# Attention: the causal mask added by the vector engine in the scores' bank, in place of a mask matmul

### Which function is being tuned?

```python
x = x + 0.5 * ffn(layernorm(x))        # mixture of 8 experts, top 2; x is (4, 1024, 256) f32
x = x + attention(layernorm(x))
x = x + 0.5 * ffn(layernorm(x))

def attention(x):                      # b=4, t=1024, 16 heads of 128, 4 groups
    Q = x @ WQ.T + bQ
    K, V = tile(x @ WK.T + bK), tile(x @ WV.T + bV)
    scores = einsum('btd,bsd->bts', Q, K)          # one score matrix over all heads
    scores = where(causal, -inf, scores)
    attn = softmax(scores) / sqrt(128)
    return einsum('bts,bsd->btd', attn, V) @ proj
```

### What does the change do?

The mask matmul and its bf16 identity are gone; the last score matmul closes the accumulation. The vector engine adds the 128x128 bf16 mask to the diagonal block in place, waits for that write, and takes the maximum as before.

```diff
@@ -322,8 +322,7 @@
                             sp.dma_start(ident[:, :], load["ident"]).then_inc(id_in, 16)
 
                         sp.wait_ge(x_in, 16 * (c + 1))
-                    for n in ("ident_b", "mask_b"):
-                        sp.dma_start(consts[n][:, :], load[n]).then_inc(att_in, 16)
+                    sp.dma_start(consts["mask_b"][:, :], load["mask_b"]).then_inc(att_in, 16)
                     for n in ("wq", "wk", "wv", "proj", "bq", "bk", "bv"):
                         sp.dma_start(load["attn"][n][0], load["attn"][n][1]).then_inc(att_in, 16)
                     sp.wait_ge(wlow, UP_READY)
...
@@ -357,7 +356,7 @@
             prep.token_weights(pool, CHUNKS - 1, wb_made)
             if load is not None:
 
-                pool.wait_ge(att_in, 16 * 9)
+                pool.wait_ge(att_in, 16 * 8)
                 for i, total in enumerate((load["attn"]["wq"][0], load["attn"]["proj"][0])):
                     flat = total.rearrange("p g d -> p (g d)")
                     pool.wait_ge(rep_in[i], 16 * (R - 1))
...
@@ -824,7 +823,7 @@
         prep_banks = [prep_bank, before_ps(STEPS - 2)]
 
         stats_made, stats_done, rstd_done, xn_done = (sem(n) for n in ("stats_made", "stats_done", "rstd_done", "xn_done"))
-        pstep = sem("pstep")
+        pstep, mask_done = sem("pstep"), sem("mask_done")
         t_made, xt_hi_done, xt_lo_done = sem("t_made"), sem("xt_hi_done"), sem("xt_lo_done")
         y_made, y_hi_done, y_lo_done = sem("y_made"), sem("y_hi_done"), sem("y_lo_done")
         v_made, shift_done, v_f_done = sem("v_made"), sem("shift_done"), sem("v_f_done")
...
@@ -977,6 +976,9 @@
 
                 i = g % QT
                 dve.wait_ge(s_made, g + 1)
+                own = s_ps[g % 2][:, i * P:(i + 1) * P]
+                nc.vector.tensor_tensor(own, own, consts["mask_b"][:, :], ALU.add).then_inc(mask_done, 1)
+                dve.wait_ge(mask_done, g + 1)
                 nc.vector.tensor_reduce(neg_max[:, g % 2:g % 2 + 1], s_ps[g % 2][:, 0:(i + 1) * P], AX.X, ALU.max,
                                         negate=True).then_inc(max_done, 1)
 
...
@@ -1123,10 +1125,8 @@
                     pairs = [(a[:, g // 2 % 2, k, here], t[:, four, k, 0:width])
                              for a, t in split_terms(yt_hi, yt_lo, xt_hi, xt_lo) for k in range(KD)]
                     for m, (q, keys) in enumerate(pairs):
-                        nc.tensor.matmul(s_ps[g % 2][:, c0:c0 + width], q, keys, start=m == 0, stop=False,
-                                         skip_group_check=True)
-                last = nc.tensor.matmul(s_ps[g % 2][:, n - P:n], consts["ident_b"][:, :], consts["mask_b"][:, :],
-                                        start=False, stop=True, skip_group_check=True)
+                        last = nc.tensor.matmul(s_ps[g % 2][:, c0:c0 + width], q, keys, start=m == 0,
+                                                stop=m == len(pairs) - 1)
                 last.then_inc(s_made, 1)
 
             def prob_transposes(g):
```

More of the change, by code:

```diff
@@ L647, in _ @@
             if fold is not None:
-                pe.wait_ge(att_in, 16 * 9)
+                pe.wait_ge(att_in, 16 * 8)
                 pe.wait_ge(folded, 3 * (R - 1) + 1)
@@ L1199, in build @@
             "eps": sb("eps", [P, CT]),
-            "ident_b": sb("ident_b", [P, P], BF16), "mask_b": sb("mask_b", [P, P], BF16),
+            "mask_b": sb("mask_b", [P, P], BF16),
         }
@@ L1227, in build @@
             "iota": a["iota"], "ident": a["ident"],
-            "ident_b": a["ident_b"], "mask_b": a["mask_b"],
+            "mask_b": a["mask_b"],
         }
@@ L1269 @@
         "bk": g["L0_attn_bK"].reshape(NG, P).T, "bv": g["L0_attn_bV"].reshape(NG, P).T,
-        "ident_b": np.eye(P, dtype=np.float32).astype(bf16),
         "mask_b": np.triu(np.full((P, P), MASKED, np.float32), 1).astype(bf16),
```

### What did one profiled run look like?

One profiled execution on the slowest core, in us unless ns is written; L12 is line 12 of the kernel. 1 busy time (PEld: TensorE's weight loads), 2 busy tenths in 40 slices (PEclk: granted clock), 3 DMA queues, 4 the chain that ended last, 5 costly groups with the idle time before them and its releaser, 6 DMA issues. The chain is left out here.

```text
span 675.0 us, 11436 instructions
## 1 busy us (share of the span) xinstructions
PE 648.6 (96%) x4032; PEld 560.8 (83%) x4032; DVE 453.3 (67%) x1294; ACT 238.6 (35%) x513; POOL 111.1 (16%) x187
## 2 busy tenths in 40 slices
PE   3999999999998997999999999989999999999998
PEld 2778978889787897899998997877888878888787
DVE  5786766766657446877777768757675666756553
ACT  3433242332423223444444444433233332333321
POOL 2111010110105403312223212101010110101100
PEclk9999999999999999999999999999999999999999
DMA  7470000000002000000000000000000000000001
GB/s 240 155 222 2 1 0 0 0 0 0 0 0 72 24 1 0 2 1 1 1 1 1 1 1 1 1 1 1 32 1 32 0 31 31 0 32 0 32 1 64
DMA packets 16456, 16.67 MB, mean 25 GB/s; under 512 B 1696, under 2 KB 15904, under 8 KB 16416
## 3 DMA queue, kind: packets, MB, share of 16 engines
q1 hardware_dynamic: 14640, 13.78, 6.4%
q10 hardware_dynamic: 1776, 2.38, 1.0%
HBM read 11.96 MB, written 4.19 MB: 24 GB/s over the span
## 5 line engine op out<-in xcount | busy, mean ns | idle before, releaser
L466 DVE TENSOR_TENSOR moe_gu<-moe_sg,s 128x512 f32<-128x512 f32 x96 | 65.7, 685 | 89.8 <-PE s L566 50.7
L566 PE MATMUL s<-xt_hi,gu_hi 128*128 128x512 f32 x384 | 124.7, 406 | 0.8 <-PEq L776 0.8
L566 PE MATMUL s<-xt_lo,gu_hi 128*128 128x512 f32 x384 | 121.0, 396 | 0.0
L566 PE MATMUL s<-xt_hi,gu_lo 128*128 128x512 f32 x384 | 120.9, 396 | 0.0
L401 ACT ACTIVATE moe_h_hi<-moe_hid 128x512 fp32r<-128x512 f32 x96 | 60.7, 632 | 159.7 <-DVE moe_hid L472 158.8
L590 PE MATMUL q<-dn_hi,moe_h_hi 128*128 128x256 f32 x384 | 109.6, 285 | 1.4 <-DVE moe_h_lo L477 1.2
L590 PE MATMUL q<-dn_hi,moe_h_lo 128*128 128x256 f32 x384 | 107.3, 279 | 0.0
L590 PE MATMUL q<-dn_lo,moe_h_hi 128*128 128x256 f32 x384 | 107.1, 279 | 0.0
L566 PEld LDWEIGHTS s<-xt_lo,gu_hi 128*128 128x128 f32 x384 | 72.3, 188 | 17.7
L566 PEld LDWEIGHTS s<-xt_hi,gu_lo 128*128 128x128 f32 x384 | 72.3, 188 | 17.7
L566 PEld LDWEIGHTS s<-xt_hi,gu_hi 128*128 128x128 f32 x384 | 68.9, 189 | 16.5 <-issue 1.3
(11 more groups left out here) (140 smaller groups left out, 1068.4 us busy)
## 6 DMA issues: line engine op xcount, KB each, us to landing
x<-in_x SPq DMA_DIRECT2D x8, 512.0 KB, 3.6
out<-x SPq DMA_DIRECT2D x7, 512.0 KB, 2.9
moe_raw_gu<-in_wq SPq DMA_DIRECT2D x3, 512.0 KB, 7.6
moe_raw_gu<-in_proj SPq DMA_DIRECT2D x3, 512.0 KB, 5.0
moe_raw_gu<-in_w_gate ACTq DMA_DIRECT2D x2, 384.0 KB, 4.9
moe_raw_gu<-in_w_up ACTq DMA_DIRECT2D x2, 384.0 KB, 6.3
moe_raw_dn<-in_w_down ACTq DMA_DIRECT2D x1, 768.0 KB, 9.3
wq<-in_wq SPq DMA_DIRECT2D x1, 512.0 KB, 3.9
```

The lines of the kernel that those rows point to most:

```text
L466: nc.vector.tensor_tensor(gu[:, fb % 2, :], sg[:, fb % 2, :], up_ps[fb % 2], ALU.mult).then_inc(gu_done, 1)
L566: last = nc.tensor.matmul(out, w[a][:, k, block_of], b[:, par, k, :], start=i == 0, stop=i == len(terms) - 1)
```

### How fast was the old version?

| what | value |
|---|---|
| time, median of 3 runs | 678.63 us (677.39 to 681.45) |
| the profiled execution's own time | 676.83 us |
| its span | 675.0 us |
| busy over the span: PE, PEld, DVE, ACT, POOL | 648.6, 560.8, 453.3, 238.6, 111.1 us |
| busy from 262 to 440 us (178 us): PE, PEld, DVE, ACT | 174.33, 159.76, 135.93, 79.75 us |
| mask matmuls (L1128) | 32, 230 ns each; weight load 96 ns |
| score matmul of 512 columns (L1126) | 391 to 421 ns |
| row maximum (L980) | 32, 279 to 1225 ns |
| granted TensorE clock from 262 to 440 us | 1.00 |

### What was expected?

TensorE was taken to set the pace in attention, with almost no slack where the chain through exp returns and the vector engine nearly a second bound. About +1.2 us a batch, 4 to 5 in all, set at +4, gave 682.6 us (677.0 to 687.0).

### Faster or slower?

The edit cost 0.95% of the run time.

| | before | after |
|---|---|---|
| time, median of 16 runs each | 677.29 us (676.1 to 681.65) | 683.23 us (681.6 to 687.66) |
| ratio after to before | | 1.0095, 95% interval 1.0079 to 1.0112 |
| the profiled execution's own time, its span | 676.83, 675.0 us | 683.15, 681.3 us |

The change made the kernel slower by 0.95% by the ratio (0.8 to 1.1%), and by 5.9 us between the medians. 682.6 us had been forecast, within 1%; the interval reaches over 1%, so the class was a near thing.

The account below looks back on a forecast made before the run.

Parts of the forecast that it names:

- That the chain has almost no slack: Scores through maximum, bias and exp to the transposes: slack none with 256 keys, about 0.17 us with 1024, little for 384 to 896.
- That the vector engine itself is late: Steps of 384 to 896 keys: little slack estimated there too, partly because the vector engine runs late; no size given.
- The size of the add: Vector engine's 128x128 add out of the scores' bank: as large as the 280 ns subtraction, plus some 0.04 us for the wait.
- That exp comes 0.25 us later: Net of the added add and the slightly earlier scores, exp comes 0.25 us later against TensorE's own order.
- What each step pays: Per batch: 128 keys gains 0.13 us, 256 to 768 lose 0.2 to 0.3 each, 896 and 1024 about 0.1 each.
- 0.13 us saved a step, 4 us in all: TensorE without the 32 mask matmuls: values matmuls start 0.13 us sooner a step, 4 us in all if nothing else waits.
- The last subtraction: Whole kernel: the summed loss of 4 to 5 us was estimated as +4, allowing for what was overlooked.
- The other side: Slack in long steps and schedule is larger than read, TensorE stays the bound, 4 us of mask matmuls come back: 675.5 us.

### Why was the prediction right?

The main cause of the outcome: the add (0.30 us, with its wait 0.33 us) stands on the chain from the scores to exp to the transposes of the probabilities, and TensorE had almost no slack at the end of that chain before the change; after it, TensorE waits there in seven of eight steps. Put on the chain beside the mask matmul, the add alone cost 7.3 us (1.80 us a batch, four batches); taking the mask matmuls away alone gave 1.5 us between the medians and 2.2 us by the batches (0.54 us a batch). The change is both together: 1.80 - 0.54 is 1.26 us a batch, where 1.33 was measured, 5.3 us in four batches and 5.9 between the medians.

**That the chain has almost no slack.** The prediction said that TensorE, though busy nearly all the time, starts the transposes with no slack in most steps. Right. Before, they began 0.05 us after the end of exp with 256, 512, 640 and 768 keys, 0.10 with 896 and 0.22 with 384 and 1024; after, 0.05 us in all steps but those of 128 keys. The same add placed behind the maximum and bias, with nothing waiting for it, left the time at 677.37 us against 676.60. So it is where the add stands, not that the vector engine (68% busy after) has 9 us more to do. That the vector engine itself is late, which the prediction put at 384 to 896 keys, showed only at 384: there the same add off the chain cost 0.2 us a step.

**The size of the add.** It was taken as large as a 280 ns subtraction, with 0.04 us for the wait: 0.32. Measured 0.296 us on average, 0.33 from its start to that of the maximum. The Trainium skill (VectorE: DVE Perf Modes, "The TRN2 errata — SBUF-src ops pay a fixed extra latency per instruction") gives (N + 151) / 0.96 ns for an f32 add of two tensors, stated for 512 and 2048 elements; as an estimate for 128 that is 291 ns. This case's traces agree within some 3%: 296 ns with the scores' bank as source and target, 282 ns out of SBUF.

**That exp comes 0.25 us later.** Right, for the one step read: with 512 keys the maximum, from which exp follows, started 0.26 us later against TensorE's own order. The mask matmul's end, for which the maximum used to wait, is replaced by the somewhat earlier end of the last score matmul.

**What each step pays.** The forecast was a gain of 0.13 us with 128 keys, losses of 0.2 to 0.3 with 256 to 768 keys and about 0.1 with 896 and 1024: +1.2 us a batch. Measured +1.33. Between the first weight loads of successive transposes, read in the second batch (the third for 128 keys), the parts are -0.06 us for 128 keys, +0.28, +0.17, +0.17, +0.24, +0.27, +0.24 for 256 to 896, and +0.01 for 1024. So the split of the long steps was off (0.24 and 0.01 for 0.1 and 0.1), and its sum right.

**The mis-sized term: "0.13 us saved a step, 4 us in all".** Read from TensorE's starts, 0.13 us is what the matmul occupies, and that is right. What it is worth is less: with no mask work at all the batches were 0.54 us shorter, 2.2 us in all. The prediction itself had said that this holds only if nothing else waits. In the steps where TensorE waits for exp, only the earlier end of the scores is gained, 0.06 to 0.11 us; in the steps of 128 and 384 keys nothing is. In the 128-key step, which was to gain the 0.13, the values start 0.54 us behind the last pair of scores with and without the matmul, and in the 384-key step the wait for the low halves of the probabilities grew from 0.33 to 0.40 us when the matmul was gone.

**The last subtraction, and luck in the number.** The step-by-step sum was 4 to 5 us and was then set at +4 for what might have been overlooked. Inside attention it came to 5.3 us, and 5.9 between the medians; the sum by steps was the better number. That 682.6 us lies 0.6 us from the 683.23 measured is in part luck: it was counted from a median of three runs, 678.63 us, where sixteen gave 677.29, and this start, 1.3 us too high, hid most of the 1.9 us by which the rise was too small. The 0.6 us between 5.3 and 5.9 was not found inside attention; in the profiled execution after the change TensorE's clock stood at half for 3.4 us ahead of it, and in that of the kernel before it did not.

**The other side** (TensorE the only bound, 675.5 us) needed slack on the chain. With the mask matmuls kept, the add alone cost 7.3 us, so there was little; and doing the add twice, another 0.33 us a step, cost 2.38 us a batch more, so after the change none is left.

### What carries over to other kernels?

An engine that is 98% busy in a stage can still be paced by a chain through other engines in most of its steps; its own work is then worth less than its occupancy (here 2 of 4 us), and work put on that chain costs its length less the slack of each step (here 0.12 to 0.34 us of 0.33 in seven of eight steps, and nothing in the one with 2 us of room; 7.3 us in all). Before work is moved to an idle engine, find the row where the chain comes back to the busy engine and read the gap between the end of what it waits for and its start: a gap of 0.05 us, step after step, is no slack, whatever the share of busy time. If the same work can stand behind the last link of the chain, it is nearly free (here 0.8 us, not clear of the noise, against 7.3).

### What did the runs show of the hardware?

The profiled execution after has a stretch at TensorE's lower clock. Busy time by window, after:

```profile
236.00:237.00 1.00, 1.00 (x8) 0.95 (x8) 0.42 (x1) 0.54 (x1) 0.00 (x0) 1.00 0.00 0
237.00:241.00 4.00, 4.00 (x12) 3.18 (x12) 2.43 (x11) 0.09 (x1) 1.22 (x2) 0.57 0.00 0
238.00:239.00 1.00, 1.00 (x4) 0.82 (x3) 1.00 (x4) 0.00 (x0) 0.00 (x0) 0.50 0.00 0
```

The columns are the stretch, its length, busy time (and instructions) of PE, PEld, DVE, ACT and POOL, then the granted clock, the DMA share and GB/s. It fell from 1.00 (2.4 GHz) to 0.50 (1.2 GHz) within this stretch, with PE busy all the time. What PE did before the fall were 24 matmuls of a single column, in the folding of the attention weights, and then matmuls of 257 columns, under which it fell:

```profile
233.73 1.84 PE L685 MATMUL q<-bq,wk 128*128 128x1 f32 x16
235.43 1.03 PE L685 MATMUL q<-wk,bq 128*128 128x1 f32 x8
236.32 2.56 PE L685 MATMUL q<-wk,wq 128*128 128x257 f32 x8
```

The same matmuls stand in the kernel before, whose profiled execution kept 1.00 there, while that of the kernel before with the add off the chain also fell to 0.50 (238 to 244 us); so the fall does not need the change, and what decides on it is not shown. The add showed one more thing that was not expected: an f32 add in place in the scores' bank takes hardly longer (296 ns) than one out of SBUF (282 ns).
